# A four-layer graph kernel: the attention layer's products, from seven f32 block products to eight in three float32r passes

## The edit

Layer 2 is written anew; the layers around it keep their code. The block products M1 to M7, their sums and their additions are gone. Every operand of layer 2 gets hi, lo and up parts: `mfold` and Wv by `split_weights`; x out of the turned banks (hi by ScalarE, lo by VectorE, up by GpSimd as lo + hi); the queries, the values and the turned probabilities (hi by ScalarE, lo and up by VectorE, out of PSUM except for the queries). The probabilities are left undivided; `mix_out` multiplies by the reciprocal of the sum. All eight score rows have a place of their own, and each stage runs over all rows before the next begins. The first half of x is turned inside layer 1's last step. The parts of the queries overwrite the adjacency, which ScalarE and GpSimd write again for layer 3 (`adj3`) during the mixes. The order of the row tiles becomes the natural one.

```diff
-            sp.wait_ge(lo_set, 3 * NB)
-            sp.dma_start(wv_sb[:], wview(wv)).then_inc(w_in["v"], 16)
...
+            sp.wait_ge(t_done, 2 * FB)
+            sp.dma_start(wv_sb[:], wview(wv)).then_inc(w_in["v"], 16)
+            sp.wait_ge(v_done, NB)
             sp.dma_start(v1_sb[:], wview(v1)).then_inc(w_in["v1"], 16)
-            sp.wait_ge(mixed, len(MIXES) * HALF)
+            sp.wait_ge(mixed, NB)
...
+            def x_up(half, f):
+                cols = slice(half * D, (half + 1) * D)
+                pool.wait_ge(xt_low, FB * half + f + 1)
+                nc.gpsimd.tensor_tensor(xt[2][:, f, cols], xt[1][:, f, cols].bitcast(F32), xt[0][:, f, cols].bitcast(F32),
+                                        ALU.add).then_inc(xt_split, 1)
...
             masks(0)
+            inverse_roots(NB, NB + HALF)
+            x_up(0, 0)
+            x_up(0, 1)
+            inverse_roots(NB + HALF, NB + HALF + 1)
+            x_up(0, 2)
+            inverse_roots(NB + HALF + 1, NB + HALF + 2)
+            x_up(0, 3)
+            inverse_roots(NB + HALF + 2, 2 * NB)
+            for f in range(FB):
+                x_up(1, f)
...
+            for m in range(NB):
+                inverse_roots(2 * NB + m, 2 * NB + m + 1)
+                if m < HALF:
+                    links_back(2 * m)
+                    links_back(2 * m + 1)
...
+            def t_step(half):
...
+                for k in range(FB):
+                    for f in range(FB):
...
+                        pe.matmul(to, m_lo[:, k, of], x_lo[:, k, cols], start=k == 0, stop=False)
+                        pe.matmul(to, m_hi[:, k, of], x_hi[:, k, cols], start=False, stop=False)
+                        if f == 0:
+                            pe.wait_ge(xt_split, FB * half + k + 1)
+                        mm = pe.matmul(to, m_up[:, k, of], x_up[:, k, cols], start=False, stop=k == FB - 1)
...
+            def s_piece(m, half, k, part):
+                q = slice(m % HALF * P, (m % HALF + 1) * P)
+                return pe.matmul(bank[:, HALF * half + m % HALF, :], tt[part][:, m // HALF, k, q],
+                                 xt[part][:, k, half * D:(half + 1) * D], start=k == 0 and part == 1,
+                                 stop=k == FB - 1 and part == 2)
+            def first_scores():
+                for k in range(FB):
+                    for m in range(HALF):
+                        if k == 0:
+                            pe.wait_ge(tt_hi_set, m + 1)
+                        if m == 0:
+                            pe.wait_ge(tt_low, k + 1)
+                        s_piece(m, 0, k, 1)
+                        s_piece(m, 0, k, 0)
+                    pe.wait_ge(tt_split, k + 1)
+                    for m in range(HALF):
+                        s_piece(m, 0, k, 2)
+            def scores(m, half):
+                if m < HALF:
+                    pe.wait_ge(tt_hi_set, FB + m + 1)
+                elif half == 0:
+                    pe.wait_ge(tt_split, 2 * FB)
+                    pe.wait_ge(masked, 2 * (m - HALF) + 2)
+                for k in range(FB):
+                    for part in (1, 0, 2):
+                        mm = s_piece(m, half, k, part)
+                if half == 1:
+                    mm.then_inc(s_done, 1)
+            def v_step(j):
...
+                pe.wait_ge(masked, 2 * (HALF + j % HALF) + 1 + j // HALF)
+                for k in range(FB):
+                    pe.matmul(bank[:, j, :], x_lo[:, k, rows], w_lo[:, k, :], start=k == 0, stop=False)
+                    pe.matmul(bank[:, j, :], x_up[:, k, rows], w_up[:, k, :], start=False, stop=False)
+                    mm = pe.matmul(bank[:, j, :], x_hi[:, k, rows], w_hi[:, k, :], start=False, stop=k == FB - 1)
...
             def turn_probs(m):
...
+                pe.wait_ge(exp_set, m + 1)
+                if m < 2:
+                    pe.wait_ge(vv_split, 2 * m + 2)
                 else:
+                    pe.wait_ge(pt_split, 2 * (m - 1))
...
+            def mix(m):
+                to = bank[:, HALF + m % HALF, :]
+                if m < HALF:
+                    pe.wait_ge(vv_split, NB)
+                else:
+                    pe.wait_ge(mixed_out, m - HALF + 1)
+                for part in (1, 0, 2):
+                    for j in range(NB):
+                        if j % HALF == 0 and part:
+                            pe.wait_ge(pt_low if part == 1 else pt_split, 2 * m + j // HALF + 1)
+                        mm = pe.matmul(to, probs_of(m)[part][j // HALF][:, j % HALF, :], vv_row(part, j),
+                                       start=part == 1 and j == 0, stop=part == 2 and j == NB - 1)
...
             def layer2():
+                pe.wait_ge(weights_set, 4)
+                t_step(0)
+                turn_x(1)
+                first_scores()
+                t_step(1)
+                for m in range(HALF):
+                    scores(m, 1)
+                for m in range(HALF, NB):
+                    scores(m, 0)
+                    scores(m, 1)
+                pe.wait_ge(weights_set, 6)
+                for j in range(6):
+                    v_step(j)
                 turn_probs(0)
+                v_step(6)
+                v_step(7)
                 turn_probs(1)
+                for m in range(NB):
+                    mix(m)
+                    if m + 2 < NB:
+                        turn_probs(m + 2)
...
+            def x_high(half):
+                for f in range(FB):
+                    act.wait_ge(x_turned, FB * half + f + 1)
+                    nc.scalar.mul(xt[0][:, f, half * D:(half + 1) * D], bank[:, HALF * half + f, :], SMALL).then_inc(xt_hi_set, 1)
+            def t_high(half):
+                for f in range(FB):
+                    at_bank = bank[:, HALF * half + f, :]
+                    act.wait_ge(t_done, FB * half + f + 1)
+                    nc.scalar.activation(tt_full[:, f, :], at_bank, ACT.Identity, scale=UP * UP, bias=tb_up[:, f:f + 1])
+                    nc.scalar.activation(tt[0][:, half, f, :], at_bank, ACT.Identity, scale=UP * UP,
+                                         bias=tb_up[:, f:f + 1]).then_inc(tt_hi_set, 1)
...
+                def x_low(half):
+                    for f in range(FB):
+                        cols = slice(half * D, (half + 1) * D)
+                        dve.wait_ge(xt_hi_set, FB * half + f + 1)
+                        V.scalar_tensor_tensor(out=xt[1][:, f, cols], in0=xt[0][:, f, cols].bitcast(F32), scalar=-1.0 / SMALL,
+                                               in1=bank[:, HALF * half + f, :], op0=ALU.mult, op1=ALU.add).then_inc(xt_low, 1)
+                def t_low(half):
+                    for f in range(FB):
+                        dve.wait_ge(tt_hi_set, FB * half + f + 1)
+                        hi, full = tt[0][:, half, f, :].bitcast(F32), tt_full[:, f, :]
+                        V.tensor_tensor(tt[1][:, half, f, :], hi, full, ALU.subtract).then_inc(tt_low, 1)
+                        V.scalar_tensor_tensor(out=tt[2][:, half, f, :], in0=full, scalar=1.0 / (1.0 - SMALL), in1=hi,
+                                               op0=ALU.mult, op1=ALU.subtract).then_inc(tt_split, 1)
...
+                def mask_scores(m):
+                    row, mask, away = score[:, m, :], masks_at[MASK_AT[m]], aways[MASK_AT[m]]
+                    dve.wait_ge(rr_set, m + 1)
+                    dve.wait_ge(s_done, m + 1)
+                    dve.wait_ge(masks_set, m + 1)
+                    for half in range(2):
+                        cols = slice(half * D, (half + 1) * D)
+                        V.scalar_tensor_tensor(out=row[:, cols], in0=bank[:, HALF * half + m % HALF, :], scalar=rr[:, m:m + 1],
+                                               in1=mask[:, cols], op0=ALU.add, op1=ALU.mult).then_inc(masked, 1)
+                    dve.wait_ge(masked, 2 * m + 2)
+                    then(V.tensor_tensor_reduce(out=row, in0=row, in1=away[:], scale=1.0, scalar=-3.0e38, op0=ALU.add, op1=ALU.max,
+                                                accum_out=peak[:, 0, m:m + 1]))
+                    V.tensor_scalar(peak[:, 1, m:m + 1], peak[:, 0, m:m + 1], -1.0, None, ALU.mult).then_inc(peak_set, 1)
+                def v_low(j):
+                    dve.wait_ge(vv_hi_set, j + 1)
+                    at_bank, hi = bank[:, j, :], vv_row(0, j).bitcast(F32)
+                    V.scalar_tensor_tensor(out=vv_row(1, j), in0=at_bank, scalar=-UP, in1=hi, op0=ALU.mult, op1=ALU.add)
+                    V.scalar_tensor_tensor(out=vv_row(2, j), in0=at_bank, scalar=1.0 / SMALL, in1=hi,
+                                           op0=ALU.mult, op1=ALU.subtract).then_inc(vv_split, 1)
+                def probs_low(m):
+                    hi, lo, up = probs_of(m)
+                    for to, by, done in ((lo, -1.0 / SMALL, pt_low), (up, 1.0 - 1.0 / SMALL, pt_split)):
+                        for h in range(2):
+                            dve.wait_ge(pt_hi_set, 2 * m + h + 1)
```

(89 more changed lines are left out.)

711 lines of the change are left out of this document (161 added, 550 removed).

## The computation

```python
x = _layernorm(x + _L0_gnn_ref(x, edge_index, ...))
x = _layernorm(x + _L1_gnn_ref(x, edge_index, ...))
# layer 2
q = x @ Wq + bq; k = x @ Wk + bk; v = x @ Wv + bv
adj = zeros((N, N)).at[edge_index[0], edge_index[1]].set(1.0)
a = q @ k.T / sqrt(512)
a = a * adj + (1.0 - adj) * -1000000.0
x = _layernorm(x + softmax(a) @ v)
x = _layernorm(x + _L3_gnn_ref(x, edge_index, ...))
```

## Where the time went without the edit

| | |
|---|---|
| median of three runs | 532.57 us (531.19 to 533.08) |
| profiled execution | 531.28 us, span 529.5 us |
| TensorE busy | 515.4 us, 97% of the span |
| VectorE busy | 410.1 us, 77% |
| ScalarE busy | 183.6 us, 35% |
| GpSimd busy | 139.9 us, 26% |
| mean granted clock of TensorE | 0.996 of 2.4 GHz |

### Its profile

How to read it: one execution, slowest core, us unless ns; L and a number is a source line. 1 busy time by engine, 2 the same in 40 slices (tenths; PEclk the granted TensorE clock), 3 DMA queues, 4 the chain that set the end, 5 groups by cost and what they waited for, 6 DMA issues and landing times.

```text
span 529.5 us, 6747 instructions
## 1 busy us (share of the span) xinstructions
PE 515.4 (97%) x2268; PEld 367.8 (69%) x2268; DVE 410.1 (77%) x885; ACT 183.6 (35%) x375; POOL 139.9 (26%) x128
## 2 busy tenths in 40 slices
PE   8999999999999999999979999999999999999995
PEld 6655554457788888888755684466678888888884
DVE  7899998889877954745584995997889794772596
ACT  6999997562023221220120000254143322230300
POOL 3000000085228404001166540363431192000022
PEclk9999999999999999999999999999999999999998
DMA  8820200000100006000000000000020110000012
GB/s 285 292 81 0 82 2 0 2 1 0 40 2 0 1 0 233 6 22 0 1 0 0 2 0 0 0 1 0 2 81 0 40 60 0 1 0 1 0 60 102
DMA packets 12183, 18.58 MB, mean 35 GB/s; under 512 B 3185, under 2 KB 3441, under 8 KB 12146
## 3 DMA queue, kind: packets, MB, share of 16 engines
q1 hardware_dynamic: 12002, 17.97, 10.2%
q10 hardware_dynamic: 144, 0.13, 0.1%
HBM read 16.00 MB, written 2.10 MB: 34 GB/s over the span
## 4 chain that ended last, share of the span: by engine, by line
PE 79%; DVE 11%; issue 3%; ACT 3%; POOL 2%; DVEq 1%; POOLq 0%; ACTq 0%
PE bank L775 17%; PE bank L751 17%; PE bank L916 11%; PE bank L965 9%; PE bank L912 5%; DVE count L1360 4%; PE bank L830 4%; PE bank L829 4%; PE bank L831 4%; PE bank L632 3%; DVE hot_key L1344 2%; PE bank L640 2%; ACT apart L1070 1%; PE bank L672 1%; PE bank L937 1%
## 5 line engine op out<-in xcount | busy, mean ns | idle before, releaser
L534 POOL TENSOR_TENSOR rstd<-veps,mhalf 128x1 f32<-128x1 f32 x32 | 22.5, 702 | 201.9 <-DVE veps L1486 201.9
L775 PE MATMUL bank<-adj,y_hi 128*128 128x512 f32 x128 | 50.6, 396 | 0.0
L775 PE MATMUL bank<-adj,y_lo 128*128 128x512 f32 x128 | 50.4, 394 | 0.0
L1360 DVE TENSOR_TENSOR count<-bank,count 128x160 f32 x128 | 41.4, 323 | 5.6 <-PE bank L672 3.0
L1070 ACT ACTIVATE apart<-col_lo,edge_key 128x128 bf16<-128x128 int16 x128 | 44.1, 396 | 0.7 <-PE bank L660 0.7
L1344 DVE TENSOR_TENSOR hot_key<-col_key,key 128x320 bf16<-128x320 int16 x128 | 35.3, 317 | 0.3
L569 POOL TENSOR_SCALAR mask<-count 128x1024 bf16<-128x1024 uint16 x8 | 23.4, 2929 | 45.7 <-DVE peak L1711 42.1
L1568 DVE SCALAR_TENSOR_TENSOR gt_lo<-gt_hi,bank 128x512 fp32r<-128x512 f32 x24 | 16.3, 680 | 23.2 <-ACT gt_hi L1179 23.2
L632 PE MATMUL bank<-w_sb,x0t 128*128 128x512 f32 x64 | 33.2, 605 | 0.5 <-ACT wqt L1064 0.2
L672 PEld LDWEIGHTS bank<-hot_key,lo_near 128*128 128x128 bf16 x128 | 11.7, 98 | 30.1 <-issue 18.2
L1077 ACT ACTIVATE lo_far<-apart,ones 128x256 bf16<-128x256 bf16 x64 | 32.1, 501 | 0.0
(11 more groups left out here) (273 smaller groups left out, 1306.5 us busy)
## 6 DMA issues: line engine op xcount, KB each, us to landing
w_sb<-in_L_gnn_W_dram SPq DMA_DIRECT2D x3, 1024.0 KB, 5.5
xs<-in_x_dram SPq DMA_DIRECT2D x2, 1024.0 KB, 6.9
v_sb<-in_L_gnn_W_dram SPq DMA_DIRECT2D x2, 1024.0 KB, 6.3
out_dram<-xs SPq DMA_DIRECT2D x7, 256.0 KB, 2.3
w_sb<-in_L_gnn_weight_dram SPq DMA_DIRECT2D x4, 256.0 KB, 6.0
wq_sb<-in_L_gnn_Wq_dram SPq DMA_DIRECT2D x1, 1024.0 KB, 10.3
wk_sb<-in_L_gnn_Wk_dram SPq DMA_DIRECT2D x1, 1024.0 KB, 12.9
wk_rows<-in_L_gnn_Wk_dram SPq DMA_DIRECT2D x1, 1024.0 KB, 5.4
```

What stands on the lines that cost most here:

```text
L534: nc.gpsimd.tensor_tensor(rstd[:, j:j + 1], veps[:, j:j + 1], mhalf[:, j:j + 1], ALU.pow).then_inc(rstd_set, 1)
L775: mm = pe.matmul(to, y[part][:, k, f * P:(f + 1) * P], m, start=n == 0 and part == 0 and i == 0, stop=n == NB - 1 and part == 1 and i == l ...
L1360: return V.tensor_tensor(count[:, :, bass.ds(at_dst, WIN)], bank[:, slot, n * KEYS:(n + 1) * KEYS].rearrange("p (h d) -> p h d", h=NB), co ...
```

## Forecast, written ahead of the run

TensorE's work was taken to bound layer 2: 131.5 of records, 10.8 of transposes and 1.2 of waiting make 143.5 against 159.82, 16.3 us less. From the median 532.57 that gives 516.3, forecast 516, range 512 to 524.

## On the chip

Change in run time: -3.2%.

The changed kernel takes 514.5 us, the median of four runs (514.38 to 515.29), beside 531.88 for the kernel before on the same chip: a ratio of 0.9675, interval 0.965 to 0.9699. The forecast was 516 in a range of 512 to 524. The profiled execution took 515.29 us with a span of 513.4; the forecast for such an execution was 515.0.

What follows compares the result with a forecast made beforehand.

Steps and rivals of the forecast that it cites:

- The account of layer 2: Layer 2: 131.5 us of float32r records, 10.8 of transposes and 1.2 of waiting, 143.5 against 159.82.
- the pace per stage: Layer 2's float32r records: 144 at 0.2333 (queries, first half-scores) and 432 at 0.2267 (scores, values, mixes), 131.5 us.
- The wait in front of the first mix: End of layer 2's values: the first mix waits for the last value block's split, 1.2 us late.
- Rival 1: Layer 2's mixes: VectorE, held up beside GpSimd, bounds them at 7.8 a row; 7 us more, 523; chance 0.20.
- VectorE's row: Layer 2's mixes: VectorE's work per row takes 5.83 us against TensorE's 6.3, 0.5 to spare.
- Rival 3: Layer 2's query products wait for GpSimd's up parts of x; gain gone from 5.5 us an add, 536 at 6; chance 0.05.
- An up part of x: Start of layer 2: one GpSimd add of 128x512 written as float32r, taken at 1.8 us.
- The last normalising of x: Start of layer 2: VectorE finishes the second half of x at 271.2, TensorE turns it at 273.1; spare 1.9.
- Rival 2: Layer 2's float32r records run at the f32 passes' pace, 0.215 each; 7.7 us less, 508; chance 0.06.
- Rival 4: Layer 2: small stalls at the five tight places eat the gain; 531 to 534, no change; chance 0.03.

Runs made afterwards that it cites:

- the last experiment: The changed kernel with each up part of x added three times by GpSimd, against the changed kernel: 522.85 us, 8.4 more.

## Review

### Why the prediction was right, and where it missed

- **The account of layer 2** closes: 143.5 were forecast, 144.47 came. Records: queries 96 x 0.2268 = 21.8, first half-scores 11.06, scores 32.96, values 96 x 0.2343 = 22.5, mixes 44.5; transposes 10.5; the wait 1.1; together 144.4. So the mechanism that was forecast is the one that the trace shows.
- **The step that missed is the pace per stage.** The prediction put the queries and first half-scores at 0.2333 because they hold a moving block, and all else at 0.2267 because it runs deep into one bank. The queries came at 0.2268, the first half-scores at 0.2304, the scores at 0.2289, the values at 0.2343 and the mixes at 0.2305 (the first at 0.2425, 5.82). The range of prices was about right and the sorting was not: the runs show that the place of the two operands sets the price. In steps whose records all have one distance it is about 0.2267 at 0, 0.2333 at 64, 0.232 at 128 and 0.229 at 192, modulo 256 bytes. In the queries all operands lie behind the counts; in the first half-scores, the scores, the values and the mixes some lie ahead of them. The errors partly cancelled, by luck: 0.8 too much for the first two, 2.1 too little for the rest.
- **What stays open about the pace:** where distances mix, these four prices don't add up. In the values two records of three are at 64 and one at 0, which would be 0.2311 in the mean; they came at 0.2343, and the dearest, 0.237, were those at 0. Since 192 empty bytes bring them all to 0.2267, the place is the cause there too, but by a rule that these runs don't show.
- **Layer 3 was taken as unchanged, and became shorter:** 108.4 us from its first product to the end of the span, where 109.6 were. Its two adjacency steps lost 0.85 each by the new place of the adjacency, and its weight products gave part of it back. That 1.2 offset the 1.0 that layer 2 was longer than forecast, which is luck: a prediction in two parts would have been wrong by 1 in each. The 0.5 by which layer 2 begins later (260.54, not 260.06) is there already at layer 1's first adjacency step (150.29, not 149.82), ahead of the change; layer 1 itself did not become longer, as forecast.
- **The wait in front of the first mix** was 1.1, forecast 1.2, and splitting it gave 1.2 back.
- **Rival 1 fell, with more room than forecast.** VectorE's row takes some 5.4 us in 6.4, not 5.83 in 6.3: its pieces follow each other every 0.60, though each is shown as 0.68.
- **Rival 3 fell.** An up part of x took 1.27 to 1.49, where 1.8 was taken. The last normalising of x ended at 270.6 (forecast 271.2), with its turn at 273.2 (273.1).
- **Rival 2 fell:** no stage of any kernel here has float32r records below 0.226 on the mean. **Rival 4 fell:** TensorE is idle for 1.1 in layer 2, all of it in front of the first mix.

Two rules of the Trainium skill can now be set beside rows, both in the page "SBUF — State Buffer", section "Who interferes with whom". By the first, VectorE's pieces out of PSUM, which have one input in SBUF, don't contend with GpSimd; the 0.68 at 375.70 above agrees, and no row of the kernel before showed it. By the second, an operation in a two-port mode or with two inputs in SBUF does; the 1.14 of normalising and the 1.79 of layer 3's lo piece agree. The section also gives TensorE two independent read ports, one for the moving operand and one for the weights; from that one would expect no effect of where one operand lies against the other. The trace differs (29.86 and 29.01 for the same 128 records), and the measurement decides.

### What to carry to other kernels

When one line of code shows two paces at the same granted clock, compare the places of its operands before its order: here 192 empty bytes were worth 3.4 us. Account for a change stage by stage and also for the stages that it only moves in memory, since a total can be right through two errors of opposite sign. Price an operation by what runs beside it in the new place, not only by its shape.

### What the runs showed of the hardware that was not expected

- A float32r product of 128x512 costs 0.2267 us in a step whose loaded weights and streamed blocks all start a multiple of 256 bytes apart, and 0.2334 where the weights start 64 behind that; in the values, where distances mix, up to 0.237. Plain f32 records kept 0.429 where the 192 bytes were put into the kernel before. Why is open: only the places were varied.
- GpSimd is slowed by VectorE as well: the same add takes 1.3 to 1.4 in the first half of the last experiment and 1.6 to 1.7 beside VectorE's two-input sums.
- The time outside the span, 1.8 to 1.9 us in nine kernels, was 3.3 to 3.7 in the one where GpSimd makes the up parts of the probabilities; the cause is open.
